# A new opening for a fused router, adapter and paged-attention kernel: where rows are split, routed and turned into rope tables before the first group

### What is the reference?

```python
# x: 8 rows x 128 tokens x 512
logits = x @ Wr.T + 5 * one_hot(language)          # 8 experts
gates = softmax over the two largest logits
h = x @ A.T                                        # 8 experts x 16
x = x + x @ W.T + 2 * (h * gates) @ B              # the first layer
q, k, v = x @ Wq.T, x @ Wk.T, x @ Wv.T             # 32 query heads, 8 key heads of 128
q, k = rope(rmsnorm(q) * qn, pos), rope(rmsnorm(k) * kn, pos)   # pos = cache length + token
keys, values = 512 paged cache rows (masked by length), then the 128 new ones
x = x + softmax(q @ keys.T / sqrt(128)) @ values @ Wo.T
```

### What was edited?

All rows are loaded once, straight into the accumulator. The products with A and Wr come first, for all eight rows, as plain float32 matmuls; routing follows for all rows at once, with the low parts of x put between its steps. GpSimd adds the identity to W0, so that x need not be added, and the product with W0 stays in PSUM until the adapter's product is added there. Sine and cosine are made in PSUM, and VectorE writes each row's rope tables from there; GpSimd waits while VectorE routes. The first two groups take their tables as they were made, without a load. Key loads go out ahead of the table stores. Rows 4 to 7 get their adapter, transpose and split inside a separate first group. Sizes in the groups behind it are the same. Lines left out are marked.

```diff
+        row_bank = [bW[:, :], bO[:, :], halves[0], halves[1], bT[0][:, :], bT[1][:, :], bQ[:, :], halves[1]]
+        turned_bank = row_bank[0:6] + [bO[:, :], bO[:, :]]
+        q_bank, kv_bank = bO[:, :], bW[:, 0:2 * HD]
...
-            load_xraw(0)
-            for c in range(2):
+            def load_x_row(b):
+                sp.dma_start(acc[:, b, :], xt[b]).then_inc(xraw_in[b], 16)
+            def load_w0(c):
                 sp.dma_start(w0raw[c], w0[c]).then_inc(w0_in[c], 16)
-            load_xraw(1)
-            load_row(0)
-            load_consts()
...
+            load_x_row(0)
+            sp.dma_start(ints[:, :], whole).then_inc(whole_in, 16)
+            sp.dma_start(reals[:, :], real).then_inc(real_in, 16)
+            load_w0(0)
+            load_w0(1)
+            load_x_row(2)
+            load_w0(2)
+            load_w0(3)
+            for b in range(4, ROWS):
+                load_x_row(b)
+            sp.dma_start(lbraw, lb).then_inc(lb_in, 16)
+            for i in range(NF):
+                wait(sp, w0_lo, i - NKV + 1)
+                sp.dma_start(first[i][1], first[i][0]).then_inc(first_in[i], 16)
+            def load_first_wo(h):
+                if h == 3:
+                    sp.wait_ge(c_hg, 2)
+                elif h:
+                    sp.wait_ge(first_lo, h)
+                sp.dma_start(first_wo[h][1], first_wo[h][0]).then_inc(first_wo_in[h], 16)
+            load_first_wo(0)
...
             sp.wait_ge(tabc_ready, 1)
-            sp.wait_ge(a_lo, 5)
             load_keys(0, 0, 0)
-            sp.wait_ge(a_lo, 6)
+            sp.wait_ge(mrow_out, 16)
+            sp.wait_ge(h_done, ROWS)
+            load_mask(0, 0)
             load_keys(0, 1, 1)
-            sp.wait_ge(prep_lo, NPREP)
-            load_wqkv(0)
-            sp.wait_ge(mrow_out, 16)
-            load_mask(0, 0)
-            sp.wait_ge(comp_out[0], 64)
-            sp.wait_ge(comp_out[1], 64)
-            load_tables(0, 0)
-            sp.wait_ge(c_hg, 2)
-            load_mask(1, 1)
+            for h in range(1, REP):
+                load_first_wo(h)
             for b in range(ROWS):
-                sp.wait_ge(c_xlo, b + 1)
-                sp.dma_start(xT_d[b], x1_place(b).bitcast(FP32)).then_inc(c_out[x1_slot(b)[0]], 16)
-                if b == 3:
-                    sp.wait_ge(c_T, 2)
-                    load_tables(1, 1)
-            for b in range(2, ROWS):
-                sp.wait_ge(c_out[x1_slot(b)[0]], x1_slot(b)[1] + 16)
-            sp.wait_ge(c_out[0], 16)
-            sp.wait_ge(c_out[1], 16)
+                store_rope(b)
+                if b % 2:
+                    store_x1(b // 2)
+            for b in range(4):
+                sp.wait_ge(c_out[b], 16)
+                sp.wait_ge(rope_out[b], 16)
             turn(0, True, True, False)
...
+            def h_products(b):
+                pe.wait_ge(xraw_in[b], 16)
+                if b == 0:
+                    pe.wait_ge(ra_in, 16)
+                wait(pe, a_hl, b - 1)
+                for c in range(KT):
+                    last = nc.tensor.matmul([bQ, bK][b % 2][:, 0:HL], acc[:, b, c * P:(c + 1) * P],
+                                            raraw[:, c * HL:(c + 1) * HL], start=c == 0, stop=c == KT - 1)
+                last.then_inc(h_done, 1)
+            def base(b):
                 pe.wait_ge(a_lo, b + 1)
-                wait(pe, a_add, b - 1)
-                wait(pe, a_hl, b - 1)
+                if b >= 6:
+                    pe.wait_ge(*((rope_ready, ROWS) if b == 6 else (c_xlo, 4)))
+                xb = x_parts(b)
                 for c in range(KT):
                     if b == 0:
                         pe.wait_ge(w0_lo, c + 1)
-                    mm3(bT[j][:, :], [xs[:, j, a, c, :] for a in range(2)],
-                        [w0T[:, a, c, :] for a in range(2)], c == 0, c == KT - 1)
-                if b == 0:
-                    pe.wait_ge(w0_lo, KT + 1)
-                for c in range(KT):
-                    last = mm3([bQ, bO][j][:, 0:HL], [xs[:, j, a, c, :] for a in range(2)],
-                               [raT[:, a, c, :] for a in range(2)], c == 0, c == KT - 1)
-                last.then_inc(a_proj, 1)
+                    mm3(row_bank[b], [xb[:, a, c * P:(c + 1) * P] for a in range(2)],
+                        [w0T[:, a, c, :] for a in range(2)], c == 0, False)
             def gated_T(i):
                 pe.wait_ge(c_hg, i + 1)
-                if i == 1:
-                    pe.wait_ge(a_hl, ROWS)
-                for b in range(ROWS // 2):
-                    last = nc.tensor.transpose(gated_bank[i][:, b * P:(b + 1) * P], hgb[:, b, :], ident[:, :])
+                pe.wait_ge(a_hl, ROWS)
+                for k in range(ROWS // 2):
+                    last = nc.tensor.transpose(gated_bank[i][:, k * P:(k + 1) * P], hgb[:, i * ROWS // 2 + k, :],
+                                               ident[:, :])
...
+            def first_group():
+                scores(0, 0, 0)
+                lora(4)
+                lora(5)
+                q_proj(0, 0, True)
+                scores(0, 0, 1)
+                k_new_T(0, 0)
+                x1_T(4)
+                x1_T(5)
+                scores(0, 0, 2)
+                q_T(0, 0)
+                x1_T(6)
+                probs_T(0, 0, 0)
+                probs_T(0, 0, 1)
+                scores(0, 0, 3)
+                x1_T(7)
+                kv_proj(0, 0, True)
+                probs_T(0, 0, 2)
+            for b in range(ROWS):
+                h_products(b)
             pe.wait_ge(ident_ready, 1)
-            for b in range(ROWS):
-                if b == ROWS - 1:
-                    gated_T(0)
-                x_products(b)
-            lora(0)
-            lora(1)
-            x1_T(0)
-            x1_T(1)
-            lora(2)
-            lora(3)
+            for b in range(4):
+                base(b)
+            gated_T(0)
+            gated_T(1)
+            base(4)
+            for b in range(4):
+                lora(b)
+            base(5)
+            for b in range(4):
+                x1_T(b)
             kv_proj(-1, 0, False)
-            x1_T(2)
             q_proj(-1, 1, False)
-            x1_T(3)
-            gated_T(1)
+            base(6)
+            base(7)
             k_new_T(-1, 1)
+            lora(7)
+            lora(6)
+            kv_proj(-1, 1, False)
             q_T(-1, 1)
-            kv_proj(-1, 1, False)
-            lora(4)
-            lora(5)
-            x1_T(4)
-            lora(6)
-            x1_T(5)
-            lora(7)
-            x1_T(6)
-            x1_T(7)
-            pe.wait_ge(c_xlo, ROWS)
-            turn(0, True, True)
+            first_group()
+            turn(0, True, True, 1)
...
+            act.wait_ge(half_ready, 1)
+            nc.scalar.activation(spare, half[:, 0:1], ACT.Exp)
             x_hi(0)
-            for c in range(KT):
-                w0_take(c)
-            ra_take()
-            for b in range(ROWS):
-                if b + 1 < ROWS:
-                    x_hi(b + 1)
-                if b == ROWS - 1:
-                    gated_hi(0)
-                activations(b)
-                for i in beside_row[b]:
-                    prep_take(i)
-                if b == 1:
-                    act.wait_ge(angle_ready, 1)
-                    nc.scalar.activation(sint, ang, ACT.Sin).then_inc(sin_ready, 1)
-                    act.wait_ge(cosarg_ready, 1)
-                    nc.scalar.activation(cost, turns, ACT.Sin).then_inc(cos_ready, 1)
-                if b == 5:
-                    second_weight(0)
+            activations(0)
+            w0_take(0)
+            activations(1)
+            w0_take(1)
+            activations(2)
+            w0_take(2)
+            activations(3)
+            w0_take(3)
+            activations(4)
+            x_hi(1)
+            activations(5)
+            x_hi(2)
+            activations(6)
+            x_hi(3)
+            lb_take()
+            activations(7)
+            for b in range(4, ROWS):
+                x_hi(b)
+            for i in range(NF):
+                first_take(i)
+            second_weight()
+            gated_hi(0)
+            gated_hi(1)
...
+            for b in range(4):
+                x1_out(b)
             k_cache_hi(-1, 1)
-            act.wait_ge(comp_ready, 8)
+            act.wait_ge(c_lo, 2)
+            act.wait_ge(angle_ready, 1)
+            nc.scalar.activation(sint, ang, ACT.Sin).then_inc(sin_ready, 1)
+            act.wait_ge(cosarg_ready, 1)
+            nc.scalar.activation(cost, turns, ACT.Sin).then_inc(cos_ready, 1)
+            nc.scalar.activation(spare, half[:, 0:1], ACT.Exp)
+            for b in range(4):
+                x1_hi(b)
             act.wait_ge(mrow_out, 16)
             kv_out(-1, 0)
             k_square(-1, 1)
-            x1_hi(2)
-            second_weight(1)
+            values_new_hi(-1, 1)
             q_out(-1, 1)
             q_square(-1, 1)
```

(264 more changed lines are left out.)

460 lines of the change are left out of this document (183 added, 277 removed).

### Where does the old version spend its time?

One profiled execution on the slowest core, in us unless ns is written; L12 is line 12 of the kernel. 1 busy time (PEld: TensorE's weight loads), 2 busy tenths in 40 slices (PEclk: granted clock), 3 DMA queues, 4 the chain that ended last, 5 costly groups with the idle time before them and its releaser, 6 DMA issues.

```text
span 1181.1 us, 28974 instructions
## 1 busy us (share of the span) xinstructions
PE 1126.0 (95%) x6656; PEld 1000.5 (85%) x6656; DVE 906.4 (77%) x1908; ACT 727.6 (62%) x1669; POOL 715.6 (61%) x885
## 2 busy tenths in 40 slices
PE   5927999999999999999999999999999999999996
PEld 4716888888988888888988888888988889888885
DVE  6726787777877787777877787777877787777875
ACT  4313666676666666676666666676666666666662
POOL 2624666766667666766667666766666666665550
PEclk8967999999999999999999999999999999999999
DMA  6444544344434444344434434344444444334410
GB/s 238 108 120 160 131 120 121 96 126 118 116 104 115 115 118 122 95 127 118 116 101 117 115 117 119 99 128 118 116 98 121 115 116 119 86 108 113 111 53 27
DMA packets 208444, 135.35 MB, mean 115 GB/s; under 512 B 162585, under 2 KB 166938, under 8 KB 208418
## 3 DMA queue, kind: packets, MB, share of 16 engines
q1 hardware_dynamic: 202866, 117.46, 36.8%
q0 software_dynamic: 5120, 16.78, 5.0%
q10 hardware_dynamic: 432, 0.80, 0.2%
HBM read 126.55 MB, written 8.40 MB: 114 GB/s over the span
## 4 chain that ended last, share of the span: by engine, by line
PE 91%; DVE 3%; DMA 2%; SPq 1%; issue 1%; POOL 1%; ACT 0%; DVEq 0%; POOLq 0%; ACTq 0%
PE bT L548 12%; PE bO L416 9%; PE bO L417 9%; PE bO L418 9%; PE bQ L416 7%; PE bQ L418 7%; PE bQ L417 7%; PE two_banks L417 6%; PE two_banks L418 6%; PE two_banks L416 6%; PE bK L418 3%; PE bK L416 3%; PE bK L417 3%; PE bW L528 2%; SPq L329 1%
## 5 line engine op out<-in xcount | busy, mean ns | idle before, releaser
L645 ACT ACTIVATE pt<-bT 128x512 fp32r<-128x512 f32 x320 | 189.8, 594 | 203.5 <-PE bT L548 203.4
L1068 DVE CUSTOM_DVE_ANT_0 pr<-two_banks,mask,small 128x640 f32<-128x640 f32 x256 | 225.3, 880 | 56.0 <-PE two_banks L418 53.7
L892 DVE TENSOR_TENSOR pt<-bT,pt 128x512 fp32r<-128x512 f32 x320 | 219.5, 687 | 45.5 <-ACT pt L645 40.1
L775 ACT ACTIVATE pr<-pr,small 128x640 f32<-128x640 f32 x256 | 211.2, 825 | 3.8 <-DVE small L1068 3.8
L1310 POOL TENSOR_SCALAR small<-small 128x1 f32<-128x1 f32 x64 | 14.8, 231 | 260.1 <-ACT kwork L768 260.0
L548 PE MATMUL bT<-ident,pr 128*128 128x128 f32 x1280 | 171.6, 273 | 0.7 <-ACT pr L775 0.7
L416 PE MATMUL two_banks<-kT,qT 128*128 128x320 f32 x512 | 163.7, 320 | 2.5 <-DVE pt L892 1.4
L417 PE MATMUL two_banks<-kT,qT 128*128 128x320 f32 x512 | 158.7, 310 | 0.0
L418 PE MATMUL two_banks<-kT,qT 128*128 128x320 f32 x512 | 158.4, 309 | 0.0
L548 PEld LDWEIGHTS bT<-ident,pr 128*128 128x128 f32 x1280 | 147.6, 141 | 9.8 <-DVE pt L892 0.9
L416 PE MATMUL bO<-pt,vs 128*128 128x512 f32 x320 | 126.1, 394 | 2.9 <-DVE acc L1090 2.9
(11 more groups left out here) (190 smaller groups left out, 2898.4 us busy)
## 6 DMA issues: line engine op xcount, KB each, us to landing
xs<-xT_scratch SPq DMA_DIRECT2D x62, 512.0 KB, 4.5
kraw<-in_kc SPq DMA_DIRECT2D x1024, 16.0 KB
mask<-mask_scratch SPq DMA_DIRECT2D x64, 256.0 KB, 3.9
rope<-rope_scratch SPq DMA_DIRECT2D x64, 256.0 KB, 4.1
wraw<-in_wq SPq DMA_DIRECT2D x30, 256.0 KB, 2.6
wraw<-in_wo SPq DMA_DIRECT2D x30, 256.0 KB, 2.6
wraw<-in_wkv SPq DMA_DIRECT2D x28, 128.0 KB, 2.4
xT_scratch<-pt SPq DMA_DIRECT2D x6, 512.0 KB, 4.3
```

What stands on the lines that cost most here:

```text
L645: return nc.scalar.activation(dst, src, ACT.Copy)
L775: nc.scalar.activation(pr[:, h, :], pr[:, h, :], ACT.Exp, bias=mins[:, h:h + 1], scale=-1.0, accum_out=sums[:, m, h:h + 1]).then_inc(exp_d ...
L892: return nc.vector.tensor_tensor(dst, src, hi.bitcast(FP32), ALU.subtract)
L1068: nc.vector.tensor_tensor_reduce(out=pr[:, h, :].rearrange("p (a n) -> p a n", a=2), in0=bS, in1=mask[:, m, :].rearrange("p (a n) -> p a n ...
```

### How long did it take before?

| what | before |
|---|---|
| time of the profiled execution, us | 1183.0 |
| span of its trace, us | 1181.1 |
| TensorE busy over the span | 1126.0 us (95%) |
| VectorE, ScalarE, GpSimd busy | 906.4, 727.6, 715.6 us |
| TensorE busy in 60 to 70, 70 to 80, 80 to 90, 90 to 100 us | 5.45, 1.11, 0.00, 9.09 us |
| granted TensorE clock in the same four stretches | 0.83, 0.59, 0.50, 0.72 |
| granted TensorE clock in 200 to 1000 us | 1.00 |

### What was expected?

The prediction took the opening to be bound by a serial chain through GpSimd and the sync queue, not by TensorE. From 1183 us it took 41 us for the earlier first eviction and added 3 us: 1145 us, range 1131 to 1161 us.

### Did it help?

Run time went down by 3.8%.

The changed kernel takes 1137.84 us, the median of four runs (1137.47 to 1137.99); before, 1183.34 us in the same comparison. The ratio is 0.9617, 95% interval 0.96 to 0.9633: 45.5 us less.

A forecast was written before the change was run, and what follows sets the result against it.

The forecast's parts named there:

- The argument: Opening: GpSimd's last rope piece ends near 59 us, key issues run to 79.7 us, first tables land near 87 us.
- the sum: Whole kernel: 1183 us, less 41 us for the earlier first scores' eviction, plus 3 us for the first group, gives 1145 us.
- the end of the logits: Opening: rows loaded and float32 logits done by about 19 us.
- the routing steps: Opening: some 20 short steps with four low parts at 0.69 us between them, done by about 31 us.
- the tables near 50: Opening, VectorE: eight rows' tables at about 0.8 us each and four low parts at 0.69 us, done by about 50 us.
- the first eviction near 64 us: End of the opening: first scores' eviction about 41 us earlier than before.
- the stretch from the routing to the tables: Opening: gates, transposes, splits and angles to about 40 us, then VectorE's tables and low parts to about 50 us.
- the stretch from the tables to the eviction: Opening, TensorE: last two rows' base products, 24 matmuls some 0.23 us apart, and keys and queries to turn; eviction near 64 us.
- The 21 us: First group's length before the change, read from evictions at 105.1 and 125.9 us.
- the 3 us: First group: takes over four transposes and splits, two adapter products and one weight split, about 3 us more.
- a risk: Opening: serial routing and in-order waits, weight splits behind GpSimd's rest included, stretch it past 105 us; near 1187 us, slower 0.04.

### Why was the prediction right?

The forecast was faster, 1145 us in a range of 1131 to 1161 us; the kernel took 1137.84 us. The main cause: the work ahead of the first group was one chain across the sync queue, GpSimd, ScalarE and VectorE, with TensorE idle (1.11 us busy in 70 to 80 us, none in 80 to 90 us), and the change ends that chain early; the first scores' eviction starts at 57.48 instead of 105.06 us. Two parts of it stand out in the experiments, a better queue order and an earlier start of routing.

- **The queue order.** The argument was that rope pieces, 32 page loads and the first table load stood one behind the other in the sync queue. With that order alone mended in the old kernel it took 1164.72 instead of 1183.05 us: 18.3 of 45.5 us. With the keys put last again in the new kernel it took 1149.1 us, 11.3 us more. The argument saw only the tables behind the keys. The keys themselves also held ScalarE for 14.76 us, up to 71.81 us, and with it the second half of the routing; by an estimate from the rows this was 7.9 of the 18.8 us by which the key's rotation came earlier in the old kernel.
- **Where the sum was too careful.** The prediction put the end of the logits near 19 us, of the routing steps near 31, of the tables near 50 and the first eviction near 64 us. They came at 15.1, 24.0, 45.0 and 57.5 us. The logits were put 3.9 us too long, the routing 3.1 us (12 against 8.9) and the stretch from the tables to the eviction 1.5 us (14 against 12.5); the stretch from the routing to the tables was put 2.0 us too short (19 against 21.0). The mechanism held; in sum the sizes ahead of the groups were 6.5 us too long.
- **The first group.** It was said to grow by 3 us from 21 us. The 21 us were a misreading: they end at the second eviction of the second group. From first eviction to first eviction the group takes 15.6 us before and 17.5 us after, 1.9 us more; the second group takes 0.3 us less and the third 1.6 us more, which was not said and whose reason is not shown. Only the 3 us stand in the sum, and the three groups together give 3.2 us, so the term came out right partly by luck. 47.6 - 3.2 = 44.4 us; the other 1.1 us lie in the last 30 us, where the granted clock fell before the change (0.85 and 0.87 in two stretches of 6 us) and stayed at 1.00 after it, and no edit reaches there.
- **What the prediction did not weigh.** It treated the float32 logits as one term among others. With the four base products put ahead of the logits the kernel took 1154.02 us, 16.2 us more: starting the router first, and hiding the base products behind it, is worth more in the new kernel than its queue order (11.3 us). The other parts are smaller: tables made by GpSimd again instead of VectorE, 1144.3 us (6.5 us more); rows 4 to 7 finished ahead of the first group again, 1143.11 us (5.3 us more).
- **GpSimd's rest.** The prediction counted the rest, GpSimd's wait while VectorE routes, only as a risk. Without it the kernel took 1147.6 us, 9.8 us more: a 128x64 addition on VectorE took 7.99 instead of 0.23 us beside six weight splits on GpSimd. The Trainium skill, "SBUF — State Buffer", section "Who interferes with whom", says that a VectorE instruction with two SBUF inputs contends with a GpSimd instruction that reads SBUF, and that of two that contend the one that comes second is blocked and not slowed; with at most one SBUF input, and outside the modes that use both ports, it doesn't contend. The traces agree in part: that addition has both inputs in SBUF, while a subtraction with one input in PSUM took 0.68 us beside GpSimd's products, as it does alone. But the addition started at 23.99 us, ahead of the first split at 24.51 us, and was the one that waited.

The parts overlap and were measured from two sides, one in the old kernel and the others in the new one. The 18.3 us of the old kernel and the 16.2, 9.8, 6.5 and 5.3 us of the new one come to 56.1 us, more than the 45.5 us, so they cannot simply be added. What the folded identity, the sums kept in PSUM and the tables read without a load give each by itself was not tried.

### What carries over to other kernels?

Before the steady state, follow the chain through the DMA queues as well as the engines. This kernel's queue took its entries in order, so page loads stood ahead of the table load that the first group waited for; and an engine that takes a late load in its order holds up all that stands behind it there. Start the longest chain of small dependent steps first, here the router, and put the large products behind it. Keep GpSimd's two-input work out of the stretch in which VectorE runs such a chain on SBUF operands, even if GpSimd then stands idle.

### What was not expected of the hardware?

- A small VectorE operation can lose far more than one GpSimd operation's time: 7.99 us beside six splits of about 1.24 us each that ran without a gap. In the changed kernel, where only two splits stood together, VectorE came in between, and two of its operations took 1.77 and 1.40 us (0.69 and 0.43 us where nothing ran beside them), the second split 1.74 instead of 1.28 us. Why it did not get in between the six, and why it waited though it had started first, stays open. The page of the Trainium skill named above, "SBUF — State Buffer", says in the same section that the wait is for the whole of the other instruction; as an estimate from the splits' rows that would be about 1.3 us, and the measurement, 7.99 us, decides.
- The mean granted TensorE clock was 0.83 in 40 to 50 us after the change, behind an idle stretch of 1.90 us that ended at 39.33 us: 0.60 in 40 to 42 and 0.55 in 42 to 44 us, so mostly the lower level of 1.2 GHz, and 1.00 again from 44 us on. Matmuls of 128x512 took 0.63 us in the record there instead of 0.39 us.
- The float32 logits ended at 15.1 us where 19 had been forecast. The four matmuls of 128x136 for one row, shown as eight records, follow each other every 0.93 us in the last rows (starts at 12.14, 13.07 and 13.99 us), and every 0.93 us for all eight rows where the base products ran ahead of them. The first two rows took 1.94 and 1.99 us (starts at 4.65, 6.59 and 8.58 us), although the granted clock reads 1.00 there too; why is not shown.
